# First-norm row statistics of chunks 12 to 31 moved from VectorE to ScalarE, and the weight casts issued after x

**Profiler page.** One profiled execution on the slowest core, in us unless ns is written; L12 is line 12 of the kernel. 1 busy time (PEld: TensorE's weight loads), 2 busy tenths in 40 slices (PEclk: granted clock), 3 DMA queues, 4 the chain that ended last, 5 costly groups with the idle time before them and its releaser, 6 DMA issues.

```text
span 1011.0 us, 15140 instructions; the slowest of 8 cores (1003.1 to 1011.0 us)
## 1 busy us (share of the span) xinstructions
PE 775.5 (77%) x4674; PEld 382.2 (38%) x4674; DVE 540.3 (53%) x1401; ACT 371.5 (37%) x720; POOL 87.9 (9%) x142
## 2 busy tenths in 40 slices
PE   1642879985447989989725577678998999999995
PEld 1621334443224444444412223223434444444442
DVE  2447586883338888877756788888632011000000
ACT  1311345542224564554445645545712320034100
POOL 6202000000000000000021101111122000100001
PEclk9997789999768999999966797979997999999998
DMA  9999999999995000000241125654578301310033
GB/s 175 166 201 227 205 153 127 116 121 118 122 148 158 2 1 1 2 1 1 37 79 42 72 106 180 206 177 151 215 215 255 113 1 21 42 21 1 1 41 42
DMA packets 32976, 102.78 MB, mean 102 GB/s; under 512 B 5377, under 2 KB 6657, under 8 KB 32386
## 3 DMA queue, kind: packets, MB, share of 16 engines
q0 software_dynamic: 17728, 58.99, 37.3%
q1 hardware_dynamic: 14978, 42.80, 12.3%
q10 hardware_dynamic: 192, 0.02, 0.0%
HBM read 108.34 MB, written 46.14 MB: 153 GB/s over the span
## 4 chain that ended last, share of the span: by engine, by line
PE 51%; DVE 19%; issue 14%; another core or an unknown queue 5%; DMA 5%; ACT 2%; DVEq 1%; POOL 1%; ACTq 0%; POOLq 0%
PE pX L1318 6%; PE pCR L1318 5%; PE pX L1185 5%; PE pCR L1185 5%; DMA WVb<-WV 5%; PE pVA L1143 4%; PE pVB L1145 4%; PE pCA L1333 3%; PE pVA L1333 3%; PE pCB L1334 3%; PE pVB L1334 3%; DVE cvt L939 2%; DVE p1s L632 1%; PE pT L1115 1%
## 5 line engine op out<-in xcount | busy, mean ns | idle before, releaser
L1143 PE MATMUL pVA<-WVb,hT 128*128 128x512 bf16 x256 | 100.1, 391 | 0.3 <-DVE big L947 0.3
L1145 PE MATMUL pVB<-WVb,hT 128*128 128x512 bf16 x256 | 100.0, 391 | 0.0
L1185 PE MATMUL pX<-OWb,ob 128*128 128x512 bf16 x256 | 65.5, 402 | 18.1 <-DVE OWb L856 15.9
L455 ACT ACTIVATE crbf<-kk 128x16 bf16<-128x16 f32 x32 | 6.9, 216 | 181.6 <-DVE kk L901 181.6
L1318 PE MATMUL pX<-OWb,x 128*128 128x512 bf16 x256 | 62.2, 387 | 1.6 <-DVE OWb L1071 1.6
L1185 PE MATMUL pCR<-OWb,ob 128*128 128x512 bf16 x256 | 62.1, 386 | 0.0
L1081 DVE TENSOR_TENSOR h<-pVA,Rb 128x512 f32<-128x512 f32 x4 | 2.8, 692 | 109.0 <-PE pVB L1336 109.0
L1318 PE MATMUL pCR<-OWb,x 128*128 128x512 bf16 x256 | 60.8, 380 | 0.0
L620 ACT ACTIVATE WVb<-pX,hcol 128x512 bf16<-128x512 f32 x16 | 11.0, 687 | 98.8 <-PE pX L1318 98.8
L808 DVE BATCH_NORM_STATS2 bn<-x 128x6 f32<-128x512 f32 x32 | 22.0, 687 | 47.2 <-DMA x<-x_in 46.5
L1185 PEld LDWEIGHTS pX<-OWb,ob 128*128 128x128 bf16 x256 | 25.9, 102 | 52.2 <-issue 25.0
(11 more groups left out here) (329 smaller groups left out, 1852.6 us busy)
## 6 DMA issues: line engine op xcount, KB each, us to landing
x<-x_in SPq DMA_DIRECT2D x32, 512.0 KB, 25.3
d_hw<-hw POOLq DMA_DIRECT2D x8, 2048.0 KB, 162.0
y<-x SPq DMA_DIRECT2D x32, 512.0 KB, 4.3
x<-d_hw POOLq DMA_DIRECT2D x8, 2048.0 KB, 14.2
x<-wmod POOLq DMA_DIRECT2D x24, 512.0 KB, 53.6
d_h<-ob SPq DMA_DIRECT2D x16, 256.0 KB, 2.1
WVb<-WV POOLq DMA_DIRECT2D x4, 512.0 KB, 39.9
OWb<-OW POOLq DMA_DIRECT2D x4, 512.0 KB, 72.0
```

The source lines that it names most:

```text
L1143: e.matmul(T["pVA"], T["hT"][:, j * 128:(j + 1) * 128], T["WVb"][:, j * 1024: j * 1024 + 512], start=(j == 0), stop=(j == 7))
L1145: m = e.matmul(T["pVB"], T["hT"][:, j * 128:(j + 1) * 128], T["WVb"][:, j * 1024 + 512: (j + 1) * 1024], start=(j == 0), stop=(j == 7))
L1185: m = e.matmul(T[bank], T["outT"][:, j * 128:(j + 1) * 128], T["OWb"][:, j * 1024 + half * 512: j * 1024 + half * 512 + 512], start=(j == ...
```

**Starting point.**

| what | value |
|---|---|
| time before, median (range) of 3 runs | 1011.52 us (1011.21 to 1011.69) |
| the profiled execution: its time / span of its slowest core | 1012.8 us / 1011.0 us |
| busy in the span: PE, DVE, ACT, POOL | 775.5, 540.3, 371.5, 87.9 us |
| key projections (L1136) of the 32 chunks: first, last start | 61.3 us, 490.7 us |
| ScalarE pass over a chunk: L441 (Identity), x32 | mean 1227 ns |
| VectorE L808, half of a chunk's statistics, x32 | mean 687 ns; 46.5 us idle before it, ended by DMA x<-x_in |
| casts d_hw<-hw, x8, 2048 KB each | median 162.0 us from issue to landing |
| loads x<-x_in, x32, 512 KB each | median 25.3 us from issue to landing |
| SyncE's queue, x loads of chunks 8 to 31 | issued from 77.66 us, over 233.43 us |

**Computes.**

```python
h = _layernorm(x) * (1 + ca) + sa           # first norm: mean and variance of each row
x = x + ga * attn(h)                         # cumulative (linear) attention, 16 heads of 64
h = _layernorm(x) * (1 + cb) + sb
x = x + gb * ffn(h)                          # light FFN on all rows, heavy FFN (1024 -> 4096 -> 1024)
...                                          # on 1024 rows that a router picks
def _layernorm(x, axis=-1, eps=1e-5):
    m = jnp.mean(x, axis=axis, keepdims=True)
    v = jnp.var(x, axis=axis, keepdims=True)
    return (x - m) / jnp.sqrt(v + eps)
```

**Patch.** Chunks 0 to 11 keep `first_stats`. For chunks 12 to 31 ScalarE makes two passes over the chunk: `row_sum` (sum of the row) at the end of iteration n-9, `row_squares` (sum of squares about the mean) at the end of iteration n-8. Between them VectorE scales the sum to minus the mean (`first_mean`, 128x1) at the end of iteration n-9. ScalarE also does `normed(c + 1)` ahead of `second_var(c - 2)`. GpSimd waits for every x chunk before it issues the eight casts. The new semaphores' declaration is left out.

```diff
+NBN = 12
...
-    sb("mv", [128, 2 * NCH]); sb("rs1", [128, NCH]); sb("nb1", [128, NCH]); sb("bn", [128, 12])
+    sb("mv", [128, 2 * NBN]); sb("ms", [128, NCH]); sb("nmu", [128, NCH]); sb("ssq", [128, NCH]); sb("rs1", [128, NCH]); sb("nb1", [128, NCH]); sb("bn", [128, 12])
...
-    T["jkD"], T["jkA"] = bigh[:, 2048:3072], T["outbf"]
+    T["jkD"], T["jkA"], T["jkB"] = bigh[:, 2048:3072], T["outbf"], bigh[:, 3072:4096]
...
     load_mod("sb", 3)
     e.wait_ge(S["ga_mm"], 2)
     load_mod("gb", 5)
+    for k in range(NXS):
+        e.wait_ge(S["x", k], 16 * (NCH // NXS))
     for p in range(4):
         e.dma_start(T["d_hw1"][p * 256:(p + 1) * 256, :], T["hw1"][p * 256:(p + 1) * 256, :]).then_inc(S["cast1"], 16)
     for p in range(4):
...
             e.wait_ge(S[done], ser + 1)
             e.copy(pdst[:, :, t, :], T[TRIG_BANKS[ser][t]][:, 0:256].rearrange("p (k n) -> p k n", k=8)).then_inc(S["pev"], 1)
     def first_rstd(g):
-        e.wait_ge(S["ln_mv"], 4 * g + 4)
         rs = T["rs1"][:, 4 * g: 4 * g + 4]
-        e.activation(rs, T["mv"][:, 8 * g + 1: 8 * g + 8: 2], AF.Ln, bias=T["kcol"][:, 2:3]).then_inc(S["act"], act.up())
+        if 4 * g < NBN:
+            e.wait_ge(S["ln_mv"], 4 * g + 4)
+            e.activation(rs, T["mv"][:, 8 * g + 1: 8 * g + 8: 2], AF.Ln,
+                         bias=T["kcol"][:, 2:3]).then_inc(S["act"], act.up())
+        else:
+            e.wait_ge(S["ln_sq"], 4 * g + 4 - NBN)
+            e.activation(rs, T["ssq"][:, 4 * g: 4 * g + 4], AF.Ln, scale=T["kcol"][:, 1:2],
+                         bias=T["kcol"][:, 2:3]).then_inc(S["act"], act.up())
         e.wait_ge(S["act"], act.n)
         e.activation(rs, rs, AF.Exp, scale=T["kcol"][:, 3:4]).then_inc(S["ln_rs"], 1)
+
+    def row_sum(n):
+        e.wait_ge(S["x", n % NXS], 16 * (n // NXS + 1))
+        if n > NBN:
+            e.wait_ge(S["ln_sq"], n - NBN)
+        e.wait_ge(S["ln_sum"], n - NBN)
+        e.activation(T["jkB"], xrow(T, n), AF.Identity, accum_out=T["ms"][:, n:n + 1]).then_inc(S["ln_sum"], 1)
+
+    def row_squares(n):
+        e.wait_ge(S["ln_mu"], n + 1 - NBN)
+        e.wait_ge(S["ln_sum"], n + 1 - NBN)
+        e.activation(T["jkB"], xrow(T, n), AF.Square, bias=T["nmu"][:, n:n + 1],
+                     accum_out=T["ssq"][:, n:n + 1]).then_inc(S["ln_sq"], 1)
 
     def normed(c):
         e.wait_ge(S["ln_nb"], c // 4 + 1)
...
         exps(c)
         if c in RSTD_AT:
             first_rstd(RSTD_AT[c])
+        if c + 1 < NCH:
+            normed(c + 1)
         if c >= 2:
             second_var(c - 2)
         if c == 20:
             second_rstd(0)
-        if c + 1 < NCH:
-            normed(c + 1)
         if c == 1:
             for half, bank in enumerate(("pX", "pCR")):
                 e.wait_ge(S["ga_mm"], half + 1)
...
             heads_out(c - 1)
         if c + 1 < NCH:
             turned(c + 1)
+        if NBN <= c + 8 < NCH:
+            row_squares(c + 8)
+        if NBN <= c + 9 < NCH:
+            row_sum(c + 9)
         if MOD_AT <= c < MOD_AT + 6:
             mod_copy(c - MOD_AT)
     second_var(NCH - 2)
...
 
 TRIG_BANKS = (("pVA", "pVB"), ("pCA", "pCR"))
 MOD_AT = 2
-STATS_AT = [[4, 5], [6, 7], [8, 9], [10, 11]] + [[c + 8] if c + 8 < NCH else [] for c in range(4, NCH)]
+STATS_AT = [[4, 5], [6, 7], [8, 9], [10, 11]] + [[] for _ in range(4, NCH)]
 RSTD_AT = {2: 1}
 for _g in range(2, NCH // 4):
     RSTD_AT[4 * (_g - 1)] = _g
...
         e.wait_ge(S["dve"], dve.n)
         e.bn_aggr(T["mv"][:, 2 * c: 2 * c + 2], T["bn"]).then_inc(S["ln_mv"], 1)
 
+    def first_mean(n):
+        e.wait_ge(S["ln_sum"], n + 1 - NBN)
+        e.tensor_scalar(T["nmu"][:, n:n + 1], T["ms"][:, n:n + 1], -1.0 / D, None, ALU.mult).then_inc(S["ln_mu"], 1)
+
     def first_shift(g):
         e.wait_ge(S["ln_rs"], g + 1)
-        e.wait_ge(S["ln_mv"], 4 * g + 4)
-        e.scalar_tensor_tensor(T["nb1"][:, 4 * g: 4 * g + 4], T["mv"][:, 8 * g: 8 * g + 8: 2], -1.0,
-                               T["rs1"][:, 4 * g: 4 * g + 4], ALU.mult, ALU.mult).then_inc(S["ln_nb"], 1)
+        nb, rs = T["nb1"][:, 4 * g: 4 * g + 4], T["rs1"][:, 4 * g: 4 * g + 4]
+        if 4 * g < NBN:
+            e.wait_ge(S["ln_mv"], 4 * g + 4)
+            e.scalar_tensor_tensor(nb, T["mv"][:, 8 * g: 8 * g + 8: 2], -1.0, rs,
+                                   ALU.mult, ALU.mult).then_inc(S["ln_nb"], 1)
+        else:
+            e.wait_ge(S["ln_mu"], 4 * g + 4 - NBN)
+            e.tensor_tensor(nb, T["nmu"][:, 4 * g: 4 * g + 4], rs, ALU.mult).then_inc(S["ln_nb"], 1)
 
     for c in range(4):
         first_stats(c)
...
             first_stats(n)
         if c in RSTD_AT:
             first_shift(RSTD_AT[c])
+        if NBN <= c + 9 < NCH:
+            first_mean(c + 9)
         if c == MOD_AT + 4:
             shift_row()
         if c == MOD_AT + 6:
```

More of the change, by code:

```diff
@@ L53 @@
     "kcol",
-    "ln_mv", "ln_rs", "ln_nb", "hn", "hn_tp", "hTe", "kproj", "vals", "kk_c", "kk_d", "cr", "dw",
+    "ln_mv", "ln_sum", "ln_mu", "ln_sq", "ln_rs", "ln_nb", "hn", "hn_tp", "hTe", "kproj", "vals", "kk_c", "kk_d", "cr", "dw",
     "dens", "den_read", "cv", "cum", "t2", "t1", "car", "ot_a", "ot_b", "oTe", "o_a", "o_b", "xh_a", "xh_b",
```

**After the run.** The kernel now needs 3.9% less time.

The time fell from 1011.61 to 971.68 us (971.14 to 972.14): ratio 0.9606, 95% interval 0.9589 to 0.9622.

The account below looks back on a forecast made before the run. TensorE was taken to set the attention stage's pace, 10.75 us a chunk, except where late x stalled it. 1011.5 - 45.4 + 3 = 969, less a microsecond or two, gave 968 us, 8 times in 10 between 956 and 986.

Parts of the forecast that it names:

- The casts make x late: Between 235 and 324 us, casts sharing saturated DMA engines make VectorE's statistics wait three times for x, 46.5 us in all.
- 45 us of it lie on the path that sets the end: Attention stage: four iterations took 88.4 us instead of 43.0, TensorE standing still with VectorE; about 45 us lost.
- Casts done near 400 us, hidden: Held casts start some 215 to 235 us on and end near 400, within attention, long before the light FFN reads them.
- Two passes on ScalarE fit into its wait, for 0 to 0.3 us an iteration, 3 us in all: Two passes of about 1.15 to 1.23 us in 20 iterations fit ScalarE's 4.21 us wait ahead of the key exponentials.
- A microsecond or two from earlier loads: x loads landing earlier were to take a microsecond or two more off the whole time.
- The sum: Whole kernel: 1011.5 - 45.4 + 3 = 969, less a microsecond or two, giving 968 us.
- The main term: Attention stage, 235 to 324 us: 45.4 us saved once VectorE and TensorE no longer stall for x.
- The two small ones: 3 us added by ScalarE's extra passes in attention; a microsecond or two taken off by earlier x loads.
- The way to the other side: Sum-to-mean handshake loops ScalarE and VectorE, 2.4 us in series over 20 iterations: 48 us added, 1014 us; slower by over 0.2%: 0.03.

**Why the prediction was right.**

**The main cause.** The time fell because the casts of the heavy weights no longer share the DMA engines with the loads of x. With that hold alone the kernel took 968.8 us, where the kernel before took 1010.5 on the same chip and the full change 970.7. The move of the statistics had no part in the gain: alone it made the kernel slower, 1026.7 against 1014.2 us.

**The casts make x late: right.** It was predicted that VectorE's three waits for x, 46.5 us, go when the casts are held. They are gone; loads of x issued between 100 and 240 us land after 6.8 us (median) and not after 130.8. How the casts delay x was not named in the prediction: from 212 to 238 us before, both queues moved the same number of packets, 107 and 108, but the casts' were 25 KB and those of x 3.6 KB, so x got 15 GB/s. The Trainium skill says in "DMA: Bandwidth & Descriptors", section "Queues, rings and completion order", that an engine goes round its queues packet by packet; the trace agrees, with 107 to 108. No run changed the size of the packets, so this part is read from traces and not tried.

**45 us of it lie on the path that sets the end: right.** Four iterations took 88.4 us and take 42.97. On one and the same core (core 3, the slowest after) the last key projection began at 489.4 and begins at 446.0 us, 43.4 earlier; in the mean of the eight cores it is 488.2 and 444.5, 43.8 earlier. TensorE's granted clock belongs to it: before, with TensorE busy for only 24 of the 60 us from 240 to 300, the mean granted clock of the two halves of that stretch was 0.77 and 0.60 of 2.4 GHz, so much of it ran at the lower level, 1.2 GHz; now it is 1.00 in both.

**Casts done near 400 us, hidden: right, and sooner.** They were issued at 213 us and the DMA engines fell idle at some 360. While they ran, with the engines' share at 0.95 to 1.0, iterations took 10.74 us.

**Two passes on ScalarE fit into its wait, for 0 to 0.3 us an iteration, 3 us in all: right in the mechanism, mis-sized.** The residual was to start 0.6 us later; measured from the hT copy it starts 3.71 us after it (272.69 - 268.98) and did 3.41 before: 0.3 later, the exponentials likewise. TensorE lost next to nothing: an iteration takes 10.74 us before and after, and the last 15 take 162.4 us where before and with the hold alone they took 162.2. Term: 3 us predicted for the attention stage, about 0.2 measured there.

**A microsecond or two from earlier loads: mostly not there.** The key projection of chunk 12, the last before the stalls, began at 239.90 us before and at 240.51 after on core 3; in the mean of the eight cores it came 0.5 us earlier (239.4 and 238.9).

**The sum, 968 against 971.7 us.** The main term, 45.4 us, measured 43.4 on core 3. The two small ones, +3 and about -2, both measured nearly nothing and cancelled in the sum, by luck. What the sum lacked lies behind the attention stage: on core 3 the span fell by 1009.6 - 969.3 = 40.3 us, 3.1 less than the attention stage gained. Of these, 2.4 are in the light FFN, whose first matmuls ran from 542.3 to 747.1 us (204.8) and now run from 499.2 to 706.4 (207.2), at a mean granted clock of 0.90 before (540 to 740 us) and 0.88 after (497 to 700), so with a little more time at the lower level. That stage has the same code in both. Two cores of the same execution took 202 us for it, but five took 206.4 to 207.2, and in four profiles with the statistics left on VectorE none of 32 cores took more than 205.3. So the longer stage was seen only with the statistics on ScalarE, and it fits the two microseconds by which the full change is behind: side by side on one chip the full change took 970.7 us and the hold alone 968.8, with the same mean over the cores but a wider scatter. Why the stage runs longer on some cores is not shown. That the move costs about as much in the end as the 3 us set down for it is luck too, for the cost lies in another stage.

**The way to the other side.** The prediction named a way to a slower kernel, a loop between sum and mean with 2.4 us in series in all 20 iterations. It did not close: VectorE waits 1.6 us for the sum, but ScalarE still has 2.09 us to spare in front of the exponentials.

**What to carry to other kernels.**

Where the DMA engines are full, look at what is needed next and what is needed much later: a bulk transfer behind which nobody waits for 300 us can wait until the loads of the running stage have landed, and holding a part of it may do, as half did here. Compare the queues' packets with their bytes in the stretch of the stall: here a queue with small packets beside one with large ones got its share of packets (107 to 108), not of bytes (0.39 to 2.72 MB). Moving work from one engine with slack to another gave nothing here. Asking for a late load one iteration earlier, on an engine that takes its work in order, cost one iteration, 10.7 us. And where the slowest of several cores sets the time, compare their scatter as well as their mean.

**What the hardware showed that was not expected.**

- The casts from device memory to device memory fill the engines at a low rate: from 225 to 345 us after, alone, 13.37 MB at a share of 100%, that is 111 GB/s, while x alone, in slices between 140 and 210 us, reached 376 to 407 GB/s. The casts' bytes are those of the bf16 copies (8 x 2 MB); the float32 that they read is twice as much. This is the casts' row after in that stretch, with 26.5 KB to a packet:

```profile
q0 software_dynamic: 504, 13.37, 100.4%
```

- Four of the eight casts issued ahead of x cost nothing that could be measured (ratio 0.9550 to the kernel before, 0.9584 with all eight held, on one chip); all eight cost some 42 us (1010.5 against 968.8).
